# A two-layer sequence block on one core: the order tables of all five engines laid out anew

## What was changed

Every place in the table has a new number. No instruction, wait, buffer or constant outside the table is changed. Which bank a product uses stays as it was, so the order in which the products follow one another in a bank changes with the order on TensorE. The sorted orders are computed by the same function.

For TensorE and a four-step cycle, the pieces without "S" stood before in the order z0, t3, back0, back1, h0, w2, turn0, turn1, ffn, z1, h1, t2, t1 and then z0, back0, back1, h0, qk, turn0, turn1, v, z1, t4, h1, w1. They now stand in the order z0, h0, back0, w2, back1, ffn, turn0, turn1, z1, h1, t4, t1 and then z0, v, h0, back0, back1, qk, t2, turn0, turn1, z1, h1, w1, t3.

```
--- before.py
+++ after.py
@@ -92,39 +92,39 @@
 
 TIMES = {
     "pe": {
-        "A": {"t1": 1.727, "qk": 2.464, "v": 3.104, "t2": 13.396, "w1": 15.526, "w2": 16.582, "t3": 20.194,
-              "ffn": 21.031, "t4": 23.164},
-        "M": {"z": (0.072, 1.118), "h": (0.374, 1.268), "turn": (2.675, 2.796), "back": (4.297, 4.362)},
-        "S": {"fuse": ((31.994, 32.02, 32.053, 32.063), (36.03, 36.043, 36.053, 36.063)),
-              "f_t": ((34.845, 34.886), (47.678, 47.711)),
-              "f_g": ((35.491, 36.491, 37.283, 38.492, 39.49, 40.371, 41.581, 42.527), (48.527, 49.527, 50.472,
-             51.472, 52.472, 53.162, 54.162, 55.162)),
-              "f_o": ((44.174, 44.533, 45.325, 46.586), (56.615, 57.615, 59.439, 60.456))},
+        "A": {"t1": 1.666, "qk": 2.621, "v": 2.083, "t2": 14.638, "w1": 15.247, "w2": 16.352, "t3": 19.325,
+              "ffn": 20.794, "t4": 25.617},
+        "M": {"z": (0.051, 1.147), "h": (0.175, 1.162), "turn": (2.881, 2.952), "back": (4.272, 4.526)},
+        "S": {"fuse": ((31.34, 31.867, 31.885, 32.154), (36.129, 36.143, 36.246, 36.34)),
+              "f_t": ((33.73, 33.769), (47.792, 47.857)),
+              "f_g": ((35.765, 36.483, 37.462, 39.062, 40.07, 40.107, 41.808, 42.033), (48.633, 50.018, 50.989,
+             51.554, 52.605, 54.122, 54.847, 55.362)),
+              "f_o": ((43.911, 44.859, 45.83, 46.988), (56.766, 57.748, 60.094, 60.761))},
     },
     "act": {
-        "A": {"xn": 0.03, "t1": 1.62, "relu": 2.572, "v": 2.868, "exp": 2.648, "sqa": 7.385, "sqb": 10.353,
-              "g3": 12.652, "t2": 14.162, "w1": 15.54, "n2": 19.424, "t3": 19.935, "n3": 22.384, "t4": 23.304},
-        "M": {"z": (0.202, 1.202), "h": (0.823, 1.396), "a": (0.28, 1.338), "norm": (3.379, 3.405, 3.415, 3.5),
-              "back": (3.881, 4.188)},
-        "S": {"f_n": ((33.43, 33.44, 33.45, 33.48), (45.828, 45.838, 45.848, 45.858)),
-              "f_t": ((34.873, 34.9), (47.665, 47.814)),
-              "f_g": ((35.695, 36.695, 37.804, 38.695, 39.751, 41.01, 42.01, 43.01), (49.01, 50.01, 51.01, 52.01,
-             53.01, 54.01, 54.973, 56.01))},
+        "A": {"xn": 0.857, "t1": 1.14, "relu": 2.59, "v": 1.932, "exp": 2.696, "sqa": 7.57, "sqb": 9.733,
+              "g3": 12.36, "t2": 14.784, "w1": 15.971, "n2": 18.859, "t3": 19.773, "n3": 24.169, "t4": 25.15},
+        "M": {"z": (0.06, 0.968), "h": (0.516, 1.126), "a": (0.552, 1.071), "norm": (3.163, 3.166, 3.223, 3.253),
+              "back": (4.207, 4.411)},
+        "S": {"f_n": ((32.67, 32.73, 32.92, 32.963), (43.467, 44.112, 45.601, 45.771)),
+              "f_t": ((34.076, 34.904), (47.912, 48.008)),
+              "f_g": ((36.528, 36.844, 37.425, 38.884, 39.463, 39.589, 42.055, 42.607), (48.469, 50.789, 51.843,
+             52.506, 53.208, 54.355, 54.968, 55.274))},
     },
     "dve": {
-        "A": {"elu": 3.313, "kvp": 3.592, "kvr": (3.792, 4.581), "kv": 5.149, "wp": (5.521, 6.273),
-              "wr": (5.901, 7.509), "rmsa": 8.398, "at1": 9.087, "at": 9.536, "rmsc": 13.049, "x2": 16.868,
-              "bn2": 17.296, "mv2": 17.318, "x3": 20.983, "bn3": 21.056, "mv3": 21.443},
-        "M": {"nb": 1.783, "clip": 1.867, "scan": (1.88, 1.89), "stat": (2.86, 2.861, 2.862, 2.863), "mean": 2.898},
-        "S": {"ln1": (-54.145, -38.201), "x4": ((32.18, 32.184), (36.194, 36.269)), "f_ln": (32.412, 44.466),
-              "out": ((44.319, 45.399, 46.696, 47.696), (57.725, 58.631, 59.691, 60.691))},
+        "A": {"elu": 3.57, "kvp": 3.89, "kvr": (4.08, 4.913), "kv": 5.449, "wp": (5.896, 7.041),
+              "wr": (6.799, 7.643), "rmsa": 8.254, "at1": 9.776, "at": 10.297, "rmsc": 12.963, "x2": 16.839,
+              "bn2": 17.881, "mv2": 18.083, "x3": 21.111, "bn3": 21.577, "mv3": 22.042},
+        "M": {"nb": 2.031, "clip": 2.245, "scan": (2.48, 2.57), "stat": (3.16, 3.221, 3.401, 3.416), "mean": 3.477},
+        "S": {"ln1": (-52.143, -38.456), "x4": ((32.375, 32.76), (36.23, 36.786)), "f_ln": (32.815, 42.877),
+              "out": ((44.574, 45.375, 47.294, 47.888), (58.92, 60.421, 61.074, 63.656))},
     },
     "pool": {
-        "A": {"kvg": (2.989, 3.05, 3.243, 3.906), "rmsa": 8.683, "rmsb": 12.343, "rmsc": 13.907, "mv2": 18.502,
-              "mv3": 21.074},
-        "M": {"mean": 2.872},
-        "S": {"ln1": (-54.51, -37.739), "keep": (0.373, 4.373, 8.355, 12.534, 16.68, 20.514, 24.368, 28.387),
-              "f_ln": (32.684, 44.752), "xb": (33.905, 46.023)},
+        "A": {"kvg": (3.492, 4.172, 4.344, 4.746), "rmsa": 9.253, "rmsb": 9.837, "rmsc": 14.803, "mv2": 18.103,
+              "mv3": 21.573},
+        "M": {"mean": 3.266},
+        "S": {"ln1": (-51.031, -35.161), "keep": (0.582, 2.742, 6.419, 9.75, 14.594, 18.7, 21.73, 26.881),
+              "f_ln": (32.764, 42.781), "xb": (35.618, 45.411)},
     },
 }
```

## What the kernel has to compute

```
x = x + attn(layernorm(x))     # 16 heads of 16, per row; see below
x = x + layernorm(x) @ ternary(W).T
x = x + bigru(layernorm(x))    # 4 layers, forward and backward
x = x + ffn(layernorm(x))      # gelu(x @ w1 + b1) @ w2 + b2, 256 -> 1024 -> 256

def attn(x):                   # every row on its own
    xn = rms(x, g1); Q, K, V = (xn @ W.T for W in (Wq, Wk, Wv))
    Q1, Q2 = split(elu(Q)); K1, K2 = split(elu(K))
    kv1, kv2 = K1 . V * SCALE, K2 . V * SCALE        # summed over heads
    a = (1 - LAMBDA_INIT) * rms(Q1 . kv1 - lmb * (Q2 . kv2), g2)
    a = rms(a, g3) + a
    return gelu(a @ W1.T) @ W2.T + a

def layer(h):                  # h_new gets + h from the second layer on
    z, t = sigmoid(h @ Wz.T + bz), tanh(h @ Wh.T + bh)
    s = scan(clip(1 - z), z * t)   # s[n] = a[n] * s[n-1] + b[n], along the sequence
    return layernorm(s (+ h)) * gamma + beta
# bigru(x) = concat(fwd layers, flipped bwd layers) @ fusion_W + fusion_b
```

## Where the time went without the edit

| | |
|---|---|
| median of 3 runs | 4782.1 us (4779.41 to 4785.07) |
| the profiled execution | 4785.73 us, span 4783.9 us |
| TensorE busy (PE) | 4451.6 us, 93% of the span |
| VectorE busy (DVE) | 4322.7 us, 90% |
| GpSimd busy (POOL) | 3419.5 us, 71% |
| ScalarE busy (ACT) | 3079.5 us, 64% |
| chain that ended last | PE 72%, DVE 11%, issue 7%, ACT 5%, POOL 3% |

### One profiled run, no edit

How to read it: one execution, slowest core, us unless ns; L and a number is a source line. 1 busy time by engine, 2 the same in 40 slices (tenths; PEclk the granted TensorE clock), 3 DMA queues, 4 the chain that set the end, 5 groups by cost and what they waited for, 6 DMA issues and landing times.

```text
span 4783.9 us, 68788 instructions
## 1 busy us (share of the span) xinstructions
PE 4451.6 (93%) x18178; PEld 2828.5 (59%) x18178; DVE 4322.7 (90%) x6809; ACT 3079.5 (64%) x5691; POOL 3419.5 (71%) x3620
## 2 busy tenths in 40 slices
PE   2678899999999999999999999999999999999998
PEld 1345566666666666666665666666566666656565
DVE  7999999999999999999999999999999999996442
ACT  1456676676666766666766667667676767676553
POOL 4887777777877778787777878777787777774111
PEclk7689999999999999999999999999999999999999
DMA  2000000000000000000000000000000000000000
GB/s 83 5 5 5 5 10 10 5 10 6 10 10 10 10 6 10 6 10 10 10 10 6 10 6 10 10 5 14 6 5 10 10 11 5 10 5 5 5 5 14
DMA packets 35694, 47.72 MB, mean 10 GB/s; under 512 B 1440, under 2 KB 34336, under 8 KB 34848
## 3 DMA queue, kind: packets, MB, share of 16 engines
q1 hardware_dynamic: 34368, 39.09, 2.4%
q10 hardware_dynamic: 864, 3.35, 0.2%
HBM read 25.66 MB, written 16.78 MB: 9 GB/s over the span
## 4 chain that ended last, share of the span: by engine, by line
PE 72%; DVE 11%; issue 7%; ACT 5%; POOL 3%; ACTq 0%; DMA 0%; DVEq 0%; SPq 0%; POOLq 0%
PE pz L1002 14%; PE ph L1002 13%; PE pf L936 9%; PE a L936 8%; PE pf L1058 8%; PE tu L1021 7%; PE tu L936 5%; PE tu L1032 4%; DVE wv L763 2%; POOL prod_g L413 2%; DVE prod L755 2%; PE a L929 2%; DVE gh L846 1%; PE a L967 1%; DVE gh L832 1%
## 5 line engine op out<-in xcount | busy, mean ns | idle before, releaser
L413 POOL TENSOR_TENSOR prod_g<-ve,qk 128x512 f32<-128x512 f32 x512 | 1008.2, 2000 | 41.6 <-DVE qk L714 38.5
L581 ACT ACTIVATE ga<-pz,bz_half 128x512 f32<-128x512 f32 x512 | 353.6, 691 | 595.8 <-PE pz L1002 595.7
L1002 PE MATMUL pz<-hs,wgru 128*128 128x512 f32 x1536 | 724.1, 594 | 0.0
L1002 PE MATMUL ph<-hs,wgru 128*128 128x512 f32 x1536 | 724.1, 594 | 0.0
L612 ACT ACTIVATE hs<-tu,cols 128x512 f32<-128x512 f32 x512 | 397.5, 779 | 475.2 <-PE tu L1032 474.9
L382 POOL TENSOR_TENSOR m_rs<-m_mv,consts 128x4 f32<-128x4 f32 x256 | 51.2, 200 | 876.8 <-DVE m_mv L860 876.8
L605 ACT ACTIVATE mn<-tu,m_rs 128x256 f32<-128x256 f32 x1024 | 535.6, 565 | 138.6 <-POOL m_rs L386 137.4
L846 DVE TENSOR_TENSOR_SCAN gh<-ga,gh 128x512 f32<-128x512 f32 x512 | 601.9, 1217 | 8.8
L755 DVE TENSOR_TENSOR prod<-qk,kv 128x2048 f32<-128x2048 f32 x256 | 597.2, 2333 | 4.5
L763 DVE TENSOR_REDUCE wv<-prod 128x128 f32<-128x2048 f32 x256 | 581.0, 2270 | 0.0
L378 POOL TENSOR_TENSOR r<-r,neg_half 128x16 f32<-128x16 f32 (+1 forms) x256 | 549.5, 2147 | 20.1
(11 more groups left out here) (118 smaller groups left out, 9383.0 us busy)
## 6 DMA issues: line engine op xcount, KB each, us to landing
xa<-in_x SPq DMA_DIRECT2D x32, 512.0 KB, 3.8
out_x<-xf SPq DMA_DIRECT2D x32, 512.0 KB, 2.9
wgru<-in_wgru SPq DMA_DIRECT2D x1, 4096.0 KB, 24.1
ff<-in_ff ACTq DMA_DIRECT2D x2, 1024.0 KB, 12.1
w12f<-in_w12f ACTq DMA_DIRECT2D x1, 768.0 KB, 7.2
wqkv<-in_wqkv SPq DMA_DIRECT2D x1, 768.0 KB, 14.7
wfuse<-in_wfuse SPq DMA_DIRECT2D x1, 512.0 KB, 22.4
rows<-in_rows ACTq DMA_DIRECT2D x1, 392.0 KB, 2.9
```

Of the source, the lines that this page charges most:

```text
L413: nc.gpsimd.tensor_tensor(first_d[:, d], v_dh[:, d].unsqueeze(2).broadcast_to([P, 2, HD, H]), k_eh.unsqueeze(1).broadcast_to([P, 2, HD, H] ...
L1002: last = nc.tensor.matmul(zh[z][:, :], wgru[:, w, z, i, c * P:(c + 1) * P], src[:, i], start=i == 0, stop=i == C - 1)
```

## Forecast, written ahead of the run

TensorE and VectorE were taken as nearly full, so only idle time could move. About 3 us a turn saved less about 1 at the fusion, over 15 turns, gave 4752 us from 4782, range 4680 to 4850 us.

## Timing with the edit

Change in run time: -2.5%.

The changed kernel takes 4666.38 us (median of four, 4664.17 to 4668.18), the kernel before 4783.59 us beside it: a ratio of 0.9753, 95% interval 0.9736 to 0.977. That is 117 us or 2.5% less, outside the predicted range of 4680 to 4850 us.

What follows compares the result with a forecast made beforehand.

Steps and rivals of the forecast that it cites:

- both engines nearly full: In the steady part, TensorE was taken as busy 1942.3 us and VectorE 1918.6 us of 2000 us.
- the waits at the fusion and for the turned tiles: TensorE's waits before fusion products and transposes back, 6 us a turn; VectorE's statistics waiting for turned tiles, 153 us a run.
- the sum: About 3 us a turn go, about 1 comes: 2 us less over 15 turns, 30 us, from 4782 to 4752 us.
- ScalarE, held by the square ahead of VectorE's `at`: A tile's square on ScalarE, 68% busy, now stands ahead of VectorE's `at` and holds ScalarE; no size of its own.
- only idle time can move: No work changes, so TensorE's idle time, 57.7 us in 2000 us or 8.1 us a turn, bounds any gain there.
- the early fusion product: First fusion product right after unit 15's last gate, some 6 us earlier; about 1 us a turn added at the fusion.
- the widened window between scan and statistics: On VectorE, the shorter window widens by roughly 0.6 us; wider windows take about 3 of 6 us a turn away.
- the fill keeps its length: The fill at the start, set by VectorE's work, was to stay as long as before.
- The forecast of the other side: Early fusion product waits out statistics to normalisation, t3 holds TensorE: 4 us a turn more, 60 us, 4842 us; slower 0.40.

## Review

### Why the direction was right and the time was not

**The main cause.** In the order of before, TensorE waited in every turn of the loop ahead of the fusion of the first sequence, 2.81 us, since ScalarE did other work between the four normalisations of a unit; behind one fusion product it met the loop's edge, which is the end of the loop's body; its granted clock fell to 0.50 there; and VectorE waited for what came later by it. The new orders, taken together, took that away. A turn went from 281.54 to 272.57 us, which over twelve turns is 107.6 of the 119.1 us between the two profiled spans. VectorE's idle time in a turn went from 11.5 to 3.9 us. TensorE's went from 8.1 to 3.3 us, and the time at the lower clock from 6.8 us to none.

Parts that runs could take out: with the fusion products of each sequence in one block, VectorE's additions behind its scans and the loop's edge behind the first product, the changed kernel took 4716.16 us, 50 us more; with the same orders but the edge behind all four products 4683.03 us, so 33 us of these are the edge and the clock that falls behind it. In the kernel before, ScalarE's four normalisations put together, with the tanh ahead of them, gave 4756.8 us, 27 us less than its 4783.73 us there, and the time at the lower clock in twelve turns fell from 81.9 to 10.2 us. The two are measured from different ends and needn't add up; some 40 us are assigned to no single part, and for these the cause stays open. They can't be had by mixing: with only the places of the last part, the attention part or the recurrent part put back, the kernel took 4914.71, 6518.76 and 5995.98 us.

**Right: both engines nearly full, and the waits at the fusion and for the turned tiles are what can go.** The two VectorE groups behind these products lost 51.2 - 5.8 us of idle time in 2000 us, and TensorE's waits before fusion and transposes back fell from 44.4 to 10.0 us.

**Put at nothing in the sum, and not tested: ScalarE, held by the square ahead of VectorE's `at`.** It waits there, 26.4 us in 2000 us, 3.6 us a turn, and has no work in 29% of the stretch. That this costs nothing no run shows.

```profile
ACT sq L525 <- DVE at L785: 26.4, 37, 2.4
```

**Wrong: that only idle time can move, and so the size of the sum, 2 us a turn where 9.0 us went.** The prediction took TensorE's idle time, 8.1 us a turn, as the most that any order could return, let about 3 of the 6 us ahead of fusion and transposes back go and took 1 us back. Of these waits 6.3 us a turn became 1.4, so 4.9 us went; TensorE's whole idle time gave 8.1 - 3.3 = 4.8 us. The other 4.2 us went from what the profile calls busy: 1942.3 / 2000 x 281.54 = 273.4 us a turn before, 1975.5 / 2000 x 272.57 = 269.2 us after, for the same work. Most of that is the clock: 81.9 us at 0.50 in twelve turns are 6.8 us a turn, in which a busy TensorE falls 3.4 us of work behind (an estimate, and the most that it can be). The row of the kernel before showed a clock of 0.99 in the steady stretch, and the sum had no term for it.

A busy TensorE isn't one that works all the time for a second reason. A product of four records is shown 1.88 us long when the next starts 1.72 us after it. The Trainium skill says in Perfetto Trace Analysis, Tensor Engine Instruction, that the end of a matmul is computed from the instruction's size and not observed; the overlap of 0.16 us agrees with that. VectorE was the better gauge here: its idle time before, 11.5 us a turn, is above the 9.0 us that went, and TensorE's 8.1 us is below it. It stands in the same row as TensorE's.

**Wrong: that the early fusion product costs about 1 us a turn.** The prediction let it come 6 us earlier, right after the last gate; by the order two attention pieces still stand between, and its wait fell from 2.81 to 1.34 us. The four normalisations now follow one another, behind both tanh and the second layer norm and ahead of the square; put together in the kernel before, they brought this wait to 1.11 us. With three products queued ahead of the loop's edge, the edge is covered as well. The place of the loop's edge wasn't considered at all: it is not seen in an order read modulo a turn.

**Wrong in its strength: the widened window between scan and statistics as the source of the gain.** The shorter window widened by three small operations for one, 1.2 for 0.4 us by their lengths in the trace, which is 0.8 us and not 0.6. VectorE's wait for the turned tiles did fall, from 37.6 to 5.8 us in 2000 us. But moving the statistics later on VectorE alone, on top of the normalisations together and the edge moved, took the kernel from 4762.93 to 4872.47 us. The time at the lower clock rose there as well, from 23.9 to 44.4 us in twelve turns. That the direction came out right is in part luck: the gain was put on this window, and the cost on a place that gained. Alone the window is worth nothing; that it pays where the transposes back and the attention products on TensorE move with it is argued from the changed kernel and not shown by a run.

**Wrong: that the fill keeps its length.** The third load of the input, when only the attention part has work, was issued at 161.27 us for 165.67 us, and the first of the loads compared above at 758.10 us for 772.85 us, 14.8 us earlier; the stretch behind the last one grew by 3.3 us. No run separated the cause of either.

**The forecast of the other side, 4 us a turn more,** was not met. The early fusion product waits less and not more. The transposed block t3 behind VectorE's `elu` does hold TensorE, 6.9 us in 2000 us, but that is 0.9 us a turn.

### What to carry to other kernels

Where several in-order queues are all nearly full, look at the idle time of each, and not only of TensorE: here VectorE's, 11.5 us a turn, left room for the 9.0 us that went, and TensorE's, 8.1 us, did not. TensorE's busy time is to be read together with its granted clock: a mean of 0.99 hid a fall to 0.50 in every turn. A wait between two engines is worth what remains when the next wait takes its place: the same edit gave 33 us in one order and nothing in the other. A part of a set of orders that fit one another, put into another set, can cost far more than either set does. Put the loop's edge where the engine has several instructions queued behind its last wait.

### What was not expected of the hardware

The granted clock of TensorE falls for a few us in a loop where the engine is 97% busy, in the turns read here within some 5 us behind a wait of 2 to 3 us, or behind one of 1.1 to 1.3 us and the hole of some 2 us at the loop's edge that follows it. A turn with 3.4 us at 0.50 was 1.7 us longer than one without in the changed kernel with the blocks and the edge behind one product, and 1.5 us longer in the kernel before with the normalisations put together.

The loop's edge on TensorE shows as a hole without a releaser when one product (1.7 us of work) stands between the last wait and the edge: 2.04 and 2.35 us, at a clock of 1.00. With four products queued (7.17 us) it was 0.24 us, and with three (5.45 us) at most 0.6 us, 1.8 us over seven turns. The Trainium skill says in Advanced Engine Details and Errata, Sequencer Loop, that further engine instructions can be read and queued while a control instruction is executed; queued work covering the edge fits that, but how the 2 us come about no run here shows.

An instruction of VectorE isn't equally long everywhere: the combined subtract and multiply on 1024 values takes 1.22 us at one place of the turn before and 2.28 us at another.

```profile
1977.63 1.22 DVE L832 SCALAR_TENSOR_TENSOR gh<-ga,gh 128x1024 f32<-128x1024 f32 x1
...
1994.04 2.28 DVE L832 SCALAR_TENSOR_TENSOR gh<-ga,gh 128x1024 f32<-128x1024 f32 x1
```

At the second place GpSimd was in its products on `prod_g`, four in a row from 1990.70 us on, and at the first it was not. So it is throughout: of 69 such instructions between 1500 and 2700 us of the kernel before, the 34 with none of these products beside them all take 1.22 us, and the 35 that lie wholly beside them 1.40 to 2.29 us. No run moved the one away from the other.
